# A three-layer gated feed-forward kernel on eight cores: order of sums at the turn to h2, order of w3's products, place of x1's reload, last tile in two column halves

## The edit

Four things. At the turn to h2, `sums4` for the third and fourth group is called ahead of the weight sums of the unit two on, not behind it. In `last`, the first four feature chunks and the last four are done tile by tile (the waits for two w3 chunks then stand ahead of each of these blocks), the 24 between as before. The reload of x1 for the second half (`X1T`, 2 MB) is issued after the first tile's `final`, not ahead of it. The very last tile is multiplied, scaled, added and summed in two column halves; VectorE normalises the left half, ScalarE the right half, and two queues store them. Semaphores and a spare column of the two sums (not shown) go with it.

```diff
+            s_.wait_ge(s_ln, 16)
+            s_.dma_start(out=y[OWN - 128:OWN, 0:512],
+                         in_=xz(23)[:, 0:512]).then_inc(s_xzs[2], 16)
             for u in range(21, 24):
                 s_.wait_ge(s_xzs[u % 3], 16 * (u // 3 + 1))
+            s_.wait_ge(s_yl, 16)
...
             def last(h):
-                def product(tile, ic):
-                    W = w3b(ic // 2)
-                    for e in range(2):
-                        mm = t.matmul(P[W3PAIR[tile % 4]][:, e * 512:(e + 1) * 512],
-                                      r0(ic // 16, tile // 4, ic % 16)[:, (tile % 4) * 128:
-                                                                       (tile % 4 + 1) * 128],
-                                      W[:, (ic % 2) * E + e * 512:(ic % 2) * E + e * 512 + 512],
-                                      start=(ic == 0), stop=(ic == HC - 1))
-                    return mm
+                def product(tile, ic, e):
+                    return t.matmul(P[W3PAIR[tile % 4]][:, e * 512:(e + 1) * 512],
+                                    r0(ic // 16, tile // 4, ic % 16)[:, (tile % 4) * 128:
+                                                                     (tile % 4 + 1) * 128],
+                                    w3b(ic // 2)[:, (ic % 2) * E + e * 512:
+                                                 (ic % 2) * E + e * 512 + 512],
+                                    start=(ic == 0), stop=(ic == HC - 1))
 
                 Q = 32 * (h + 1)
-                for ic in range(HC):
+
+                t.wait_ge(s_cast, 48 * h + 34)
+                for tile in W3BEGIN:
+                    if tile == 3:
+                        t.wait_ge(s_gel, 4 * Q - 4)
+                        t.wait_ge(s_k1, Q)
+                    if tile == 1:
+                        t.wait_ge(s_k3, Q)
+                        t.wait_ge(s_d1, Q)
+                    if tile == 2:
+                        t.wait_ge(s_gel, 4 * Q - 2)
+                    if tile == 0:
+                        t.wait_ge(s_gel, 4 * Q)
+                    for ic in range(4):
+                        for e in range(2):
+                            product(tile, ic, e)
+                for ic in range(4, 28):
                     if ic % 2 == 0:
                         t.wait_ge(s_cast, 48 * h + 32 + ic // 2 + 1)
-                    if ic == 15:
-                        t.wait_ge(s_gel, 4 * Q)
-                    for tile in (W3BEGIN if ic == 0 else range(4)):
-                        if ic == 0 and tile == 3:
-                            t.wait_ge(s_gel, 4 * Q - 4)
-                            t.wait_ge(s_k1, Q)
-                        if ic == 0 and tile == 1:
-                            t.wait_ge(s_k3, Q)
-                            t.wait_ge(s_d1, Q)
-                        if ic == 0 and tile == 2:
-                            t.wait_ge(s_gel, 4 * Q - 2)
-                        if ic == 0 and tile == 0:
-                            t.wait_ge(s_gel, 4 * Q)
-                        mm = product(tile, ic)
-                        if ic == HC - 1:
-                            mm.then_inc(s_w3, 1)
+                    for tile in range(4):
+                        for e in range(2):
+                            product(tile, ic, e)
+                t.wait_ge(s_cast, 48 * h + 48)
+                for tile in range(4):
+                    for ic in range(28, HC):
+                        for e in range(2):
+                            mm = product(tile, ic, e)
+                    mm.then_inc(s_w3, 1)
                 for tile in range(4, 8):
                     t.wait_ge(s_sum, 16 + 8 * h + tile - 3)
-                    for ic in range(HC):
-                        mm = product(tile, ic)
-                    mm.then_inc(s_w3, 1)
+                    if h == 1 and tile == 7:
+                        for e in range(2):
+                            for ic in range(HC):
+                                mm = product(tile, ic, e)
+                            mm.then_inc(s_w3, 1)
+                    else:
+                        for ic in range(HC):
+                            for e in range(2):
+                                mm = product(tile, ic, e)
+                        mm.then_inc(s_w3, 1)
...
+            def final_halves():
+                k, u = 31, 23
+                for e in range(2):
+                    s.wait_ge(s_sum, k + 1 + e)
+                    s.activation(x1b(e)[:, 0:512], xz(u)[:, e * 512:(e + 1) * 512], AF.Square,
+                                 bias=0.0, scale=1.0,
+                                 accum_out=SSQ[:, k + e:k + e + 1]).then_inc(s_sq, 1)
+                root(k)
+                s.wait_ge(s_nmr, k - 5)
+                s.activation(xz(u)[:, 512:1024], xz(u)[:, 512:1024], AF.Identity,
+                             bias=NMR[:, k:k + 1], scale=RS[:, k:k + 1]).then_inc(s_lna, 1)
+                s.wait_ge(s_lna, 1)
+                s.dma_start(out=y[(u - 8) * 128:(u - 7) * 128, 512:1024],
+                            in_=xz(u)[:, 512:1024]).then_inc(s_yl, 16)
...
                 load_xz(8 + 8 * h)
                 load_xz(9 + 8 * h)
-                if h == 0:
-                    s.wait_ge(s_x1ts, 16)
-                    s.dma_start(out=X1T, in_=x1t).then_inc(s_x1tl, 16)
                 for tile in range(8):
+                    if h == 1 and tile == 7:
+                        final_halves()
+                        break
                     final(h, tile)
+                    if h == 0 and tile == 0:
+                        s.wait_ge(s_x1ts, 16)
+                        s.dma_start(out=X1T, in_=x1t).then_inc(s_x1tl, 16)
 
...
+            def final_halves():
+                k, u, a = 31, 23, 15
+                ps = P[W3PAIR[3]]
+                for e in range(2):
+                    lo, hi = e * 512, (e + 1) * 512
+                    v.wait_ge(s_w3, 16 + e)
+                    v.tensor_tensor(ps[:, lo:hi], ps[:, lo:hi], S3B[:, lo:hi],
+                                    ALU.mult).then_inc(s_s3, 1)
+                    v.wait_ge(s_s3, 16 + e)
+                    v.wait_ge(s_xzl[u % 3], 16 * (u // 3 + 1))
+                    v.scalar_tensor_tensor(xz(u)[:, lo:hi], xz(u)[:, lo:hi], RS[:, a:a + 1],
+                                           ps[:, lo:hi], ALU.mult, ALU.add,
+                                           accum_out=NM[:, k + e:k + e + 1]).then_inc(s_sum, 1)
+                v.wait_ge(s_sum, k + 2)
+                v.tensor_tensor(NM[:, k:k + 1], NM[:, k:k + 1], NM[:, k + 1:k + 2],
+                                ALU.add).then_inc(s_nmb, 1)
+                v.wait_ge(s_nmb, 1)
+                v.scalar_tensor_tensor(MM[:, k:k + 1], NM[:, k:k + 1], 1.0 / (E * E),
+                                       NM[:, k:k + 1], ALU.mult, ALU.mult).then_inc(s_mm2, 1)
+                v.wait_ge(s_sq, k + 2)
+                v.tensor_tensor(SSQ[:, k:k + 1], SSQ[:, k:k + 1], SSQ[:, k + 1:k + 2],
+                                ALU.add).then_inc(s_ssb, 1)
+                v.wait_ge(s_ssb, 1)
+                v.wait_ge(s_mm2, k - 5)
+                v.scalar_tensor_tensor(VAR[:, k:k + 1], SSQ[:, k:k + 1], 1.0 / E,
+                                       MM[:, k:k + 1], ALU.mult,
+                                       ALU.subtract).then_inc(s_var, 1)
+                factors(k, 1)
+                v.tensor_scalar(xz(u)[:, 0:512], xz(u)[:, 0:512], RS[:, k:k + 1],
+                                NMR[:, k:k + 1], ALU.mult, ALU.add).then_inc(s_ln, 1)
...
                 for q in range(16):
                     for u in range(4):
                         n = 64 * st + 4 * q + u
+                        if st == 1 and q == 0 and u < 2:
+                            sums4(h, u + 2)
                         if n + 2 < 128:
                             weight_sums(h, n + 2)
                         if st == 0 and q == 15 and (u == 1 or u == 2):
                             sums4(h, u - 1)
-                        if st == 1 and q == 0 and u < 2:
-                            sums4(h, u + 2)
                         if st == 1 and q == 15 and u == 2:
                             cast(h, 160)
...
-                final(h, 7)
+                    final(0, 7)
+                else:
+                    final_halves()
```

More of the change, by code:

```diff
@@ L99, in build @@
     CST = sb("CST", [128, 1], F32)
-    NM = sb("NM", [128, 32], F32)
+    NM = sb("NM", [128, 33], F32)
     MM = sb("MM", [128, 32], F32)
-    SSQ = sb("SSQ", [128, 32], F32)
+    SSQ = sb("SSQ", [128, 33], F32)
     VAR = sb("VAR", [128, 32], F32)
@@ L191, in build @@
         sem("s_rs"), sem("s_nmr"), sem("s_x1b"), sem("s_ln"), sem("s_tp"), sem("s_te"))
+    s_lna, s_yl = sem("s_lna"), sem("s_yl")
+    s_nmb, s_ssb = sem("s_nmb"), sem("s_ssb")
     s_wl, s_cast = sems("s_wl", NS), sem("s_cast")
```

## The program it belongs to

```python
# x: 16384 x 1024, wq wk wv: 64 x 1024, wo: 1024 x 64
K, V, Q = x @ wk.T, x @ wv.T, x @ wq.T
context = (Q @ (K.T @ V)) * sqrt(3/64)
x = layernorm(x + context @ wo.T)
# w1, w2: 4096 x 1024, h1, h2: 4096 x 4096, w3: 1024 x 4096 (all ternary, with scales per output)
h = silu((x @ w1.T) * w1_s) * ((x @ w2.T) * w2_s)
h = gelu((h @ h1.T) * h1_s)
h = gelu((h @ h2.T) * h2_s)
y = layernorm(x + (h @ w3.T) * w3_s)
```

## The kernel as it stood

| | |
|---|---|
| time, median of 3 runs | 2498.94 us (2498.54 to 2500.81) |
| profiled execution, its own time | 2499.86 us |
| span of that execution, slowest core | 2498.3 us (cores: 2491.7 to 2498.3) |
| TensorE matmul busy | 2365.6 us (95%) |
| VectorE busy | 1250.2 us (50%) |
| ScalarE busy | 909.6 us (36%) |
| granted TensorE clock, mean of each core | 0.965 to 0.972 of full |
| HBM traffic over the span | 191 GB/s |
| chain that ended last | TensorE 83%, DMA 9%, VectorE 5% |

### One profiled run, no edit

How to read it: one execution, slowest core, us unless ns; L and a number is a source line. 1 busy time by engine, 2 the same in 40 slices (tenths; PEclk the granted TensorE clock), 3 DMA queues, 4 the chain that set the end, 5 groups by cost and what they waited for, 6 DMA issues and landing times.

```text
span 2498.3 us, 31781 instructions; the slowest of 8 cores (2491.7 to 2498.3 us)
## 1 busy us (share of the span) xinstructions
PE 2365.6 (95%) x11586; PEld 1120.4 (45%) x11586; DVE 1250.2 (50%) x2212; ACT 909.6 (36%) x937; POOL 0.7 (0%) x7
## 2 busy tenths in 40 slices
PE   4557999999999999999999999999999999999998
PEld 3554444444444444444434444444444444444443
DVE  3335565545455754545435555445445754545534
ACT  1003442345444444444301211344444444444301
POOL 0000000000000000000000000000000000000000
PEclk8656999999999999999999999999999999999999
DMA  9998665454555445454574444354544545454553
GB/s 318 341 341 269 230 229 194 152 181 159 186 174 178 168 168 169 169 184 156 201 268 171 164 155 154 140 186 167 187 169 169 176 161 176 161 185 171 200 211 118
DMA packets 66041, 478.18 MB, mean 191 GB/s; under 512 B 7328, under 2 KB 7456, under 8 KB 16608
## 3 DMA queue, kind: packets, MB, share of 16 engines
q1 hardware_dynamic: 57248, 441.54, 51.2%
q10 hardware_dynamic: 8640, 34.61, 4.2%
HBM read 457.24 MB, written 18.87 MB: 191 GB/s over the span
## 4 chain that ended last, share of the span: by engine, by line
PE 83%; DMA 9%; DVE 5%; ACT 1%; issue 1%; DVEq 0%; SPq 0%; ACTq 0%
PE P L419 57%; PE P L355 17%; PE P L433 7%; DMA R<-xg 7%; DMA WST<-w 2%; DVE S L778 1%; DVE S L904 1%; ACT WR L594 1%; DVE T L778 1%; DVE WR L778 1%; DVE S L706 0%; DVE P L778 0%; PE P L486 0%; DVE R L755 0%; DVE S L735 0%
## 5 line engine op out<-in xcount | busy, mean ns | idle before, releaser
L419 PE MATMUL P<-S,WR 128*128 128x512 bf16 x5120 | 1191.9, 380 | 6.3 <-DVE S L778 5.6
L778 DVE TENSOR_TENSOR WR<-WR 128x512 bf16<-128x512 bf16 (+1 forms) x1024 | 435.0, 487 | 688.2 <-ACT WR L594 687.3
L419 PEld LDWEIGHTS P<-S,WR 128*128 128x128 bf16 x5120 | 501.1, 98 | 613.2 <-issue 11.8
L594 ACT CAST WR<-WST 128x2048 bf16<-128x2048 f32 x256 | 484.4, 1896 | 526.0 <-PE P L419 446.4
L419 PE MATMUL P<-R,WR 128*128 128x512 bf16 x2048 | 526.5, 380 | 1.1 <-ACT R L627 1.1
L355 PE MATMUL P<-R,WR 128*128 128x512 bf16 x2048 | 446.7, 380 | 2.0 <-ACT R L546 2.0
L419 PEld LDWEIGHTS P<-R,WR 128*128 128x128 bf16 x2048 | 200.6, 98 | 244.2 <-issue 3.7
L355 PEld LDWEIGHTS P<-R,WR 128*128 128x128 bf16 x2048 | 199.6, 98 | 244.5 <-issue 8.1
L627 ACT ACTIVATE R<-P,SC 128x512 bf16<-128x512 f32 x256 | 169.8, 687 | 300.2 <-DVE P L778 300.2
L433 PE MATMUL P<-S,R 128*128 128x512 bf16 x1024 | 226.5, 383 | 11.6 <-ACT R L627 4.3
L486 PE MATMUL P<-S 128*128 128x128 bf16 x992 | 100.8, 293 | 92.5 <-DVE S L904 92.5
(11 more groups left out here) (60 smaller groups left out, 444.8 us busy)
## 6 DMA issues: line engine op xcount, KB each, us to landing
WST<-h SPq DMA_DIRECT2D x256, 1024.0 KB, 5.3
WST<-w SPq DMA_DIRECT2D x96, 1024.0 KB, 5.7
R<-xg SPq DMA_DIRECT2D x31, 2048.0 KB, 22.7
R<-x1s ACTq DMA_DIRECT2D x16, 512.0 KB, 5.4
y<-R ACTq DMA_DIRECT2D x16, 512.0 KB, 3.1
S<-xn SPq DMA_DIRECT2D x8, 512.0 KB, 21.6
R<-xn ACTq DMA_DIRECT2D x8, 512.0 KB, 4.7
x1s<-S ACTq DMA_DIRECT2D x8, 512.0 KB, 4.2
```

The lines of the kernel that those rows point to most:

```text
L419: mm = t.matmul(bank(pi, j), wru(n, b)[:, i * 128:(i + 1) * 128], operand(st, f, 4 * u + i), start=(u == 0 and i == 0), stop=(u == 3 and i ...
L594: s.copy(wru(n, 0, 4), wst(c)).then_inc(s_wc, 1)
L778: return v.tensor_tensor(out, a, b, op)
```

## On the chip

Change in run time: -0.43%.

The changed kernel takes 2490.42 us (median of 15 runs) against 2499.73 us for the kernel before, measured beside it (15 runs): 9.3 us less. In some executions of either kernel one die or both ran at a lower granted clock and took 2522 us or more, and the ratios here leave these out. The ratio is 0.9957, 95% interval 0.9945 to 0.9969: faster by 0.43%, about 10.7 us (7.7 to 13.7). The profiled execution's own time is 2491.35 us, its slowest core's span 2489.8 us. TensorE's matmul busy time is 2360.0 us (95%), VectorE's 1250.4 us (50%), ScalarE's 911.0 us (37%), and the granted clock is 0.969 to 0.972 on the cores. TensorE does the same 11,586 matmuls in 5.6 us less busy time, and its mean granted clock on the slowest core rose from 0.965 to 0.970: with the waits went some slow matmuls behind them.

What follows compares the result with a forecast made beforehand. TensorE was taken to bound the kernel, idle where the change acts; 18.1 us of gains less 6 us of new waits left 12.1 us, so 2487 us was forecast, between 2480 and 2494.

Steps and rivals of the forecast that it cites:

- turn to h2: In each half, activation sums called before weight sums fill VectorE's idle time: 4.0 us credited of 5.6 us waits.
- x1's reload: In half 0 it delays w3's chunks: stalls of 3.2 and 0.3 us plus 1.5 us of slower matmuls, 5.0 us.
- order of w3's products: At w3, tile-by-tile work covers 4.3 us of gelu waits and 3.3 us of waits before the fifth tile.
- new wait: At w3's last chunk, asked for 16 matmuls earlier: 3 us given back in each half, 6 us.
- strongest case against: Last-chunk waits of 5.7 us per half, slow matmuls behind, turn's wait only moved: about 2496; within 0.2% 0.13, slower 0.03.
- The last tile's halves: At the kernel's end, squares of 1.06 us and the passes before them halve, less an added sum: about 1.5 us.
- The sum: Over the whole kernel, 18.1 us of gains less 6 us given back at w3's last chunks leaves 12.1 us.
- 18.1 us: Over the whole kernel, all TensorE idle time and end work credited as removed, before anything is given back.

## Afterwards

### Why the prediction was right, and which of its terms were off

The forecast was 2487 us, faster, between 2480 and 2494; the changed kernel took 2490.42 us against 2499.73 us, a ratio of 0.9957 (0.9945 to 0.9969). **The gain comes from TensorE's waits at the turn to h2 and from x1's reload, which no longer stands ahead of w3's loads:** with the old order at the turn alone put back the kernel lost 6.2 us again, with the reload alone put back 5.0 us, each by some 4 us either way. The new order of w3's products brought nothing as a whole that was measured: its last block makes a new wait, which costs what its first block wins. The mechanisms were as forecast, but that the sum came out is in part luck: the turn was worth more than credited, and the last block cost more than was set against it.

- *The turn to h2 was credited with 4.0 us, from 5.6 us of waits for activation sums, which VectorE was to make while it stood idle for a ScalarE cast.* The mechanism was right: that idle time was 2.67 us with the old order, and with the new one VectorE makes the sums in it. The size was too small: 6.2 us. The wait in each half fell from 2.8 to 1.1 us, 3.4 us in both. The term left out the clock: behind the 2.8 us wait eight matmuls took 3.26 to 3.55 us in half 0 (3.43 us on the slowest core, at a granted clock of 0.54), and behind the 1.1 us wait 1.89 us at 1.00. In half 1 this came on three of the eight cores; as a mean over the cores it is 1.9 us in both halves. That the wait would move to the next unit, part of the strongest case against, came true for these 1.1 us.
- *x1's reload was credited with 5.0 us: stalls of 3.2 and 0.3 us and 1.5 us of slow matmuls.* Put back alone it cost 5.0 us of time; w3 of half 0 grew from 116.0 to 122.8 us on the median core. The size was right, though so close an agreement says little where the measurement is uncertain by 4 us.
- *The order of w3's products was to win 4.3 us at the first chunks and 3.3 us ahead of the fifth tile, and to give 6 us back by a new wait for the last chunk, 3 us in each half: 1.6 us net.* Both waits went, and the new one came: 4.8 and 1.6 us on the slowest core, 3.1 and 1.9 us as means over the cores, so its size was about right. With the old order put back in both blocks the ratio was 0.9956, so the net is zero within some 5 us, and the 1.6 us are neither shown nor excluded. What the term lacked is again the clock behind the new wait: behind 4.82 us it fell from 1.00 to 0.50. W3 of half 0 took 122.1 us on the slowest core, against 110.7 us on a core of the same execution that met no wait in half 1, 11.4 us more with 7.9 us of waits, so by this estimate some 3.5 us went to slow matmuls.
- *So the two blocks should not be taken as one.* With the last block alone put back, and the first kept, the kernel took 2483.32 us (0.9933, 0.9914 to 0.9953), 6.0 us less than the changed kernel, and w3's longest core in half 0 fell from 122.1 to 115.2 us. The forecast had this block at 2.7 us lost (3.3 won, 6 given back). Finishing the tiles one by one asks for the last 1 MB chunk 16 matmuls (3.5 us) earlier, to save a wait of 1.7 us. The first block's 4.3 us came true: with it kept, w3 was 4.4 us shorter on the median core, both halves together, than with both blocks put back.
- *The last tile's halves were put at 1.5 us.* From the last matmul to the end it is 7.8 us in place of 9.2: 1.4 us, read from the two traces and not tried alone.
- *The sum was 12.1 us.* The parts as measured are 6.2, 5.0, 0 and 1.4, together 12.6 us; the whole is 10.7 us with an interval of 3 us on either side. Parts put back one at a time need not add up in the time of the slowest core. The sum counts one set of waits, as if all cores met it: the median core won 11.7 us, the slowest core 9.2 us, as the new waits fall unevenly on the cores.
- *The strongest case against was put at 2496 us.* It had the new wait at 5.7 us in both halves, slow matmuls behind each, and a turn that wins nothing. By these terms it is worse: 18.1 us less 11.4 us of new waits, 3.0 us of slow matmuls and the turn's 4.0 us leaves no gain, about 2499 us.

Left open: why w3's loads come so unevenly over the cores in half 0 (w3 took 112.2 to 122.1 us there). Whether the loads beside them (w3's scales and two tiles of x1), other cores' traffic or the two staging buffers set it was not tried.

### What to carry to other kernels

Before a loop is turned to finish one output early, see when the turned loop asks for its last weights: if they stream in no faster than they are used (here one w3 chunk was cast per 3.88 us and used in 3.54 us), an earlier demand turns into a wait, and only the waits on both sides of it decide. Price a wait of an engine by the wait and by the slow stretch that can stand behind it. A load that is needed 100 us later belongs behind those that are needed next: here the reload of 2 MB ahead of w3's chunks cost 5.0 us. Where a change has several parts, read each from its own stage, and on every core, since the slowest sets the time: here one part took back all that its neighbour had won (6.0 against 5.7 us).

### What was not expected of the hardware

A wait of 2.8 us at the turn could already cost TensorE its clock: in half 0, with the old order, 0.54 was granted over the 3.4 us behind it, and eight matmuls took 3.43 us in place of 1.89. But the length of the wait did not decide it alone. In half 1 the same wait of 2.8 us was followed by eight matmuls in 1.89 us on five of the eight cores, and in 2.42 to 3.52 us on the other three.

Short waits close together went the same way. With the old order of w3's products put back, seven of the eight cores met 0.74 us and, two matmuls later, 1.40 us at the start of w3 in half 1. The stretches behind the second wait (us, PE busy and matmuls, granted clock, DMA share, GB/s) on core 0 and then on core 5:

```profile
2360.50:2364.00 3.50, 3.50 (x18) 1.00 0.96 345
```

```profile
2364.60:2368.00 3.40, 3.36 (x10) 0.64 0.52 161
2368.00:2375.00 7.00, 7.00 (x32) 0.93 1.01 364
```

With the same waits w3 of half 1 took 114.9 us on core 0 and 116.6 us on core 5. The slowest core, whose first wait was 1.38 us, fell to 0.56:

```profile
2366.00:2369.40 3.40, 3.40 (x10) 0.56 0.51 171
2369.40:2375.00 5.60, 5.55 (x26) 0.97 1.00 335
```

And in the kernel before one core met 1.60 and 1.40 us at the start of w3 in half 0 and kept the full clock:

```profile
1254.70:1258.10 3.40, 3.38 (x16) 1.00 0.39 133
```

So waits of equal length ended either way, and what tips the clock is not shown by these rows.
